# Preparation stage of a convolution and feed-forward kernel: fc1_w read first in two halves, W1's products ahead of other small work, two Gram groups ahead of the long-convolution kernels

### Which function is being tuned?

```python
def cond(u, length, log_dt, C, log_A_real, A_imag, D):   # u = x, 64 x 64 x 1024
    mask = arange(L) < length[:, None]
    u_m = u * mask[:, None, :]
    dtA = (-exp(log_A_real) + 1j * A_imag) * exp(log_dt)[:, None]
    Cs = (C[..., 0] + 1j * C[..., 1]) * (exp(dtA) - 1.0) / A
    K = 2.0 * einsum('hn,hnl->hl', Cs, exp(dtA[:, :, None] * arange(L))).real
    y = irfft(rfft(u_m, 2 * L) * rfft(K, 2 * L))[..., :L] + u_m * D[:, None]
    return y * mask[:, None, :]

def ffn(h, gate_w, up_w, down_w, fc1_w, fc2_w, expert_w, ln_gamma, ln_beta):
    routing = top_k(h @ gate_w, 2)[0].sum(-1)
    shared = relu(h @ up_w) ** 2 @ down_w
    routed = (((h @ fc1_w) @ expert_w) * routing) @ fc2_w
    return layernorm(shared + routed, ln_gamma, ln_beta)

out = x + ffn(cond(x, ...), ...)
```

### Which lines change?

fc1_w is read in two halves of four row groups at the very start of SyncE's queue; the seven small reads that stood ahead of it are issued by ScalarE. The transposes take the first half's row groups first. TensorE runs the first two products of W1 ahead of the transposes of z, and the column sums of up_w are spread later. ScalarE's squares of up_w follow the same order, four of them behind the decays' exponentials and four behind its copies of the kernels. Gram groups 0 and 1 are both ahead of the kernels' products. GpSimd's first mask of x waits until the tables are ready.

```diff
--- before.py
+++ after.py
@@ -228,7 +228,8 @@
         norms_ps = misc[:, 320:322]
         sk_ps = w1_sum[:, 0:H]
 
-        fc1_in, expert_in, cond_in, gate_in, d_in = map(sem, ("fc1_in", "expert_in", "cond_in", "gate_in", "d_in"))
+        expert_in, cond_in, gate_in, d_in = map(sem, ("expert_in", "cond_in", "gate_in", "d_in"))
+        fc1_in = [sem(f"fc1_in{k}") for k in range(2)]
         up_in = [sem(f"up_in{k}") for k in range(KT)]
         norm_in = [sem(f"norm_in{k}") for k in range(6)]
         consts, consts_a = sem("consts"), sem("consts_a")
@@ -266,14 +267,9 @@
 
         @block.sync
         def _(sp):
-            sp.dma_start(logs[:, 0:N], log_A_real).then_inc(cond_in, 16)
-            sp.dma_start(logs[:, N:N + 1], log_dt.rearrange("(h o) -> h o", o=1)).then_inc(cond_in, 16)
-            sp.dma_start(C_sb, C.rearrange("h n c -> h (n c)")).then_inc(cond_in, 16)
-            sp.dma_start(aim, A_imag).then_inc(cond_in, 16)
-            for j in range(2):
-                sp.dma_start(len_i[j * B:j * B + B, :], itok.rearrange("(b o) -> b o", o=1)).then_inc(len_in, 16)
-            sp.dma_start(len_row, itok.rearrange("(o b) -> o b", o=1).to_broadcast([P, B])).then_inc(len_in, 16)
-            sp.dma_start(fc1_sb, fc1_w.rearrange("(c p) m -> p c m", p=P)).then_inc(fc1_in, 16)
+            for k in range(2):
+                sp.dma_start(fc1_sb[:, 4 * k:4 * k + 4, :], fc1_w.rearrange("(c p) m -> p c m", p=P)[:, 4 * k:4 * k + 4, :]
+                             ).then_inc(fc1_in[k], 16)
             sp.dma_start(expert_sb, expert_w.rearrange("(c p) m -> p c m", p=P)).then_inc(expert_in, 16)
             for k in range(KT):
                 for half in range(2):
@@ -323,19 +319,27 @@
             pool.iota(position, pattern=[[P, KT], [0, B]], base=0, channel_multiplier=1).then_inc(iotas, 1)
             pool.wait_ge(masks_ready, 1)
             pool.wait_ge(x_in, 32)
+            pool.wait_ge(tables, 2)
             pool.tensor_tensor(x0, x0, x_mask[:, :], ALU.mult).then_inc(x_masked, 1)
             pool.wait_ge(k_split, 1)
             store_k(pool, 0, k_hi, k_hi_out)
 
         @block.scalar
         def _(act):
+            act.dma_start(logs[:, 0:N], log_A_real).then_inc(cond_in, 16)
+            act.dma_start(logs[:, N:N + 1], log_dt.rearrange("(h o) -> h o", o=1)).then_inc(cond_in, 16)
+            act.dma_start(C_sb, C.rearrange("h n c -> h (n c)")).then_inc(cond_in, 16)
+            act.dma_start(aim, A_imag).then_inc(cond_in, 16)
+            for j in range(2):
+                act.dma_start(len_i[j * B:j * B + B, :], itok.rearrange("(b o) -> b o", o=1)).then_inc(len_in, 16)
+            act.dma_start(len_row, itok.rearrange("(o b) -> o b", o=1).to_broadcast([P, B])).then_inc(len_in, 16)
             act.wait_ge(sines_asked, 1)
             act.activation(sin_w, turns, ACT.Sin, scale=TWO_PI).then_inc(sines_done, 1)
             act.activation(sin_h, fhalf, ACT.Sin, scale=TWO_PI).then_inc(sines_done, 1)
 
             for u in range(8):
                 act.wait_ge(ring_full, u + 1)
-                act.activation(fc1T[:, u // 2, u % 2 * 512:u % 2 * 512 + 512], ring[:, u % 2, :],
+                act.activation(fc1T[:, u % 4, u // 4 * 512:u // 4 * 512 + 512], ring[:, u % 2, :],
                                ACT.Copy).then_inc(ring_free, 1)
 
             def sine(n, t, **shift):
@@ -360,23 +364,33 @@
                 act.activation(w1_raw[:, :, :, k, :].rearrange("p w h m -> p h w m"),
                                ring[:, u % 2, :].rearrange("p (h w m) -> p h w m", h=2, w=2),
                                ACT.Copy).then_inc(ring_free, 1)
+
+            def up_squares(k):
                 up_square(2 * k)
                 up_square(2 * k + 1)
 
             w1_chunk(0)
+            up_squares(0)
             w1_chunk(1)
+            w1_chunk(2)
+            up_squares(1)
             act.wait_ge(pad_ready, 3)
             sine(1, b0, bias=half)
-            w1_chunk(2)
+            w1_chunk(3)
+            up_squares(2)
+            w1_chunk(4)
             sine(2, b3)
-            w1_chunk(3)
+            up_squares(3)
+            w1_chunk(5)
             sine(3, b4, bias=quarter_turn)
+            w1_chunk(6)
             act.wait_ge(decay_asked, 1)
             act.activation(b1, b1, ACT.Exp).then_inc(table_done, 1)
             act.wait_ge(table_asked, 4)
             act.activation(b2, b2, ACT.Exp).then_inc(table_done, 1)
-            for k in range(4, KT):
-                w1_chunk(k)
+            w1_chunk(7)
+            up_squares(4)
+            up_squares(5)
             for g in range(4):
                 u = 16 + g
                 act.wait_ge(ring_full, u + 1)
@@ -384,6 +398,8 @@
                     rows = slice(R * i, R * i + R)
                     ins = act.activation(kf[rows, 4 * g:4 * g + 4, :], own_block(u, i), ACT.Copy)
                 ins.then_inc(ring_free, 1)
+            up_squares(6)
+            up_squares(7)
             act.wait_ge(k_scaled, 1)
             act.activation(k_hi, k_sc, ACT.Copy).then_inc(k_split, 1)
             act.wait_ge(tau_ready, 1)
@@ -401,13 +417,14 @@
         @block.tensor
         def _(pe):
             pe.wait_ge(consts, 5)
-            pe.wait_ge(fc1_in, 16)
             for u in range(8):
+                if u % 4 == 0:
+                    pe.wait_ge(fc1_in[u // 4], 16)
                 if u >= 2:
                     pe.wait_ge(ring_free, u - 1)
                 for k in range(4):
-                    c = u % 2 * 4 + k
-                    ins = pe.transpose(ring[:, u % 2, k * P:k * P + P], fc1_sb[:, c, u // 2 * P:u // 2 * P + P], id32)
+                    c = u // 4 * 4 + k
+                    ins = pe.transpose(ring[:, u % 2, k * P:k * P + P], fc1_sb[:, c, u % 4 * P:u % 4 * P + P], id32)
                 ins.then_inc(ring_full, 1)
             pe.wait_ge(expert_in, 16)
             pe.wait_ge(ring_free, 8)
@@ -424,21 +441,42 @@
                                     start=(j < 2), stop=(j >= 2 * KT - 2))
                 ins.then_inc(up_sq_used, 1)
 
-            pe.wait_ge(z_ready, 1)
-            for z in range(4):
-                ins = pe.transpose(z_ps[:, z, :], z_rows[:, z, :], id32[0:H, 0:H])
-            ins.then_inc(z_turned, 1)
-            for k in range(KT):
+            def w1_product(k):
                 u = 8 + k
                 pe.wait_ge(ring_free, u - 1)
                 for c in range(CL):
                     ins = pe.matmul(ring[:, u % 2, :], fc1T[:, c, k * P:k * P + P], expert_sb[:, c, :],
                                     start=(c == 0), stop=(c == CL - 1))
                 ins.then_inc(ring_full, 1)
-                if k:
-                    w1_colsum(k - 1)
-                    up_colsum(2 * k - 2)
-                    up_colsum(2 * k - 1)
+
+            def up_colsums(k):
+                up_colsum(2 * k)
+                up_colsum(2 * k + 1)
+
+            w1_product(0)
+            w1_product(1)
+            pe.wait_ge(z_ready, 1)
+            for z in range(4):
+                ins = pe.transpose(z_ps[:, z, :], z_rows[:, z, :], id32[0:H, 0:H])
+            ins.then_inc(z_turned, 1)
+            w1_colsum(0)
+            w1_product(2)
+            w1_colsum(1)
+            up_colsums(0)
+            w1_product(3)
+            w1_colsum(2)
+            up_colsums(1)
+            w1_product(4)
+            w1_colsum(3)
+            w1_product(5)
+            w1_colsum(4)
+            up_colsums(2)
+            w1_product(6)
+            w1_colsum(5)
+            up_colsums(3)
+            w1_product(7)
+            w1_colsum(6)
+            w1_colsum(7)
 
             def gram(n):
 
@@ -454,6 +492,9 @@
 
             pe.wait_ge(z_read, 1)
             gram(0)
+            gram(1)
+            up_colsums(4)
+            up_colsums(5)
             pe.wait_ge(tables, 2)
             for g in range(4):
                 u = 16 + g
@@ -465,13 +506,11 @@
                     ins = pe.matmul(ring[:, u % 2, k * P:k * P + P], b3[:, h, :].rearrange("p h r -> p (h r)"),
                                     b0[:, h, :].rearrange("p h r -> p (h r)"), start=True, stop=True)
                 ins.then_inc(ring_full, 1)
-                if g == 0:
-                    w1_colsum(KT - 1)
-            up_colsum(2 * KT - 2)
-            up_colsum(2 * KT - 1)
             pe.wait_ge(sums_in, 1)
             pe.matmul(sk_ps, ones32[:, :], abs_own, start=True, stop=True).then_inc(sums_out, 1)
-            for n in range(1, 2 + KT):
+            up_colsums(6)
+            up_colsums(7)
+            for n in range(2, 2 + KT):
                 gram(n)
             pe.wait_ge(diag_summed, 1)
             pe.matmul(norms_ps, ones32[:, :], row_sums, start=True, stop=True)
```

### What did one profiled run look like?

How to read it: one execution, slowest core, us unless ns; L and a number is a source line. 1 busy time by engine, 2 the same in 40 slices (tenths; PEclk the granted TensorE clock), 3 DMA queues, 4 the chain that set the end, 5 groups by cost and what they waited for, 6 DMA issues and landing times. The chain is left out here.

```text
span 2032.2 us, 31724 instructions
## 1 busy us (share of the span) xinstructions
PE 1832.6 (90%) x13418; PEld 1236.2 (61%) x13418; DVE 1221.7 (60%) x2015; ACT 692.4 (34%) x822; POOL 279.2 (14%) x218
## 2 busy tenths in 40 slices
PE   6658967899999999999999999999999999999991
PEld 3436853457855686558855785568655885578640
DVE  8598876656843486436843695448743694358404
ACT  4453654223432234213522244214421252223301
POOL 0111000100311121110211121110211021111101
PEclk9878987899999999999999999999999999999996
DMA  9656669778766476656665677657665676646642
GB/s 255 228 171 219 203 225 312 228 242 303 244 218 207 160 266 222 193 185 233 227 203 183 235 239 230 179 193 249 219 193 176 224 236 215 207 182 223 249 156 72
DMA packets 121038, 437.13 MB, mean 215 GB/s; under 512 B 13760, under 2 KB 40448, under 8 KB 94016
## 3 DMA queue, kind: packets, MB, share of 16 engines
q1 hardware_dynamic: 96448, 385.55, 54.6%
q10 hardware_dynamic: 24320, 49.42, 10.1%
q0 software_dynamic: 128, 0.13, 0.0%
HBM read 381.29 MB, written 53.77 MB: 214 GB/s over the span
## 5 line engine op out<-in xcount | busy, mean ns | idle before, releaser
L1530 PE MATMUL banks<-arena 128*128 128x512 f16 x3360 | 763.9, 384 | 28.6 <-DMA arena<-weight_stream 28.6
L1498 PE MATMUL banks<-arena 128*128 128x256 f16 x5880 | 651.6, 273 | 23.6 <-DVE arena L1719 19.5
L1498 PEld LDWEIGHTS banks<-arena 128*128 128x128 f16 x5880 | 573.2, 98 | 99.5 <-DVE arena L1719 17.5
L1530 PEld LDWEIGHTS banks<-arena 128*128 128x128 f16 x3360 | 324.9, 99 | 401.6 <-DMA arena<-weight_stream 29.2
L1036 POOL TENSOR_TENSOR arena<-arena 128x256 f32<-128x256 f32 x128 | 135.3, 1086 | 678.0 <-DMA arena<-in_x 654.4
L1832 DVE TENSOR_TENSOR arena<-banks,arena 128x512 f32<-128x512 f32 x80 | 55.2, 690 | 285.4 <-PE banks L1530 285.4
L1763 DVE TENSOR_TENSOR arena<-arena 128x768 f16<-128x768 f32 (+1 forms) x160 | 193.0, 1247 | 15.3 <-ACT arena L1231 8.3
L1719 DVE TENSOR_TENSOR arena<-banks,arena 128x512 f32<-128x512 f32 x175 | 120.6, 689 | 97.4 <-PE banks L1498 91.4
L1401 PE MATMUL wide_bank<-arena 128*128 128x512 f16 (+7 forms) x1344 | 175.4, 288 | 2.1 <-ACT arena L1077 2.1
L1401 PEld LDWEIGHTS wide_bank<-arena 128*128 128x128 f16 x1344 | 118.7, 98 | 70.7 <-ACT arena L1077 2.6
L1015 POOL TENSOR_TENSOR arena<-arena 128x512 f16<-128x512 f32 (+1 forms) x34 | 57.3, 1688 | 687.9 <-ACT arena L1112 341.0
(11 more groups left out here) (228 smaller groups left out, 1506.7 us busy)
## 6 DMA issues: line engine op xcount, KB each, us to landing
arena<-weight_stream SPq DMA_DIRECT2D x210, 1280.0 KB, 6.0
arena<-k_padded ACTq DMA_DIRECT2D x64, 512.0 KB, 6.2
arena<-in_x SPq DMA_DIRECT2D x68, 256.0 KB, 4.9
arena<-in_L_ffn_down_w SPq DMA_DIRECT2D x16, 1024.0 KB, 6.9
out<-arena SPq DMA_DIRECT2D x64, 256.0 KB, 3.5
arena<-in_x ACTq DMA_DIRECT2D x60, 256.0 KB, 6.9
weight_stream<-arena SPq DMA_DIRECT2D x30, 512.0 KB, 3.5
arena<-in_L_ffn_up_w SPq DMA_DIRECT2D x26, 512.0 KB, 7.3
```

Source lines behind the costliest of these rows:

```text
L1498: ins = pe.matmul(o, wt[:, a, k, :], ops[:, A_OP[i], m, k, :], start=(i < 3 and k == j == 0), stop=(k == 3 and j == 2), skip_group_check=True)
L1530: ins = pe.matmul(o, hops[:, u, A_OP[i], a, g * P:g * P + P], wt[:, m, :], start=(i < 3 and u == n == 0), stop=(u == UNITS - 1 and n == 2) ...
```

### How fast was the old version?

| | before |
|---|---|
| median of 3 runs | 2023.38 us (2023.11 to 2026.52) |
| the profiled execution: time, span | 2033.97 us, 2032.2 us |
| granted TensorE clock, mean | 0.956 |
| busy share of the span: TensorE, VectorE, ScalarE, GpSimd | 90%, 60%, 34%, 14% |
| DMA traffic | 437.13 MB, mean 215 GB/s |

### What was expected?

The stream of seven down_w reads, gated by Gram groups, was taken to end the preparation; a landing and two groups after 73 us put the last Gram group near 81.5, 6.3 us earlier, giving 2017.1 us, range 2013.5 to 2020.8.

### Did it help?

The edit hardly moved the run time (-0.23%).

| | before | after |
|---|---|---|
| median | 2023.72 us of 14 runs (2020.43 to 2027.77) | 2020.62 us of 14 runs (2014.84 to 2028.60) |
| ratio to before, 95% interval | | 0.9977 [0.9968, 0.9987], so by the ratio 4.65 us less (2.6 to 6.5) |
| main's first read of x is issued at | 98.55 us | 95.26 us |
| granted TensorE clock, mean | 0.956 | 0.963 |

The account below looks back on a forecast made before the run.

Parts of the forecast that it names:

- Direction and place: Whole kernel: the change acts in the preparation alone, 6.3 us less, and nothing in the main part changes.
- the forecast's own 81.5: End of the preparation: the last Gram group starts near 81.5 us, some 6.3 us earlier than 87.72.
- fc1_w first lets W1 start 5 to 7 us earlier: Preparation, TensorE: transposes end near 17.5 to 19 us, W1's products start 5 to 7 us before 24.58.
- the unlikely way to a slower end: Small reads beside fc1_w's land late, z's transposes slip over 8 us: about 2028 us; slower by over 0.2% had chance 0.05.
- W1 ends at 54 to 57 us: Preparation, TensorE: earlier start and column sums and squares taken out from between the products end W1 near 54 to 57.
- the low rate: TensorE, W1's first two products: at this rate they take up to 10.06 us, now ahead of z's transposes.
- z's transposes late, tables at 62 to 63.5 us: VectorE starts its tables near 28 to 29 us, not 24.76; tables at 62 to 63.5 against 60.0.
- The kernels' products start near 63.5 us: TensorE held the kernels until 67.3 us before; now they start near 63.5 and end near 67.5, against 71.4.
- The last reads wait for Gram group 2: Group 8's read waits for Gram group 2, behind kernels, their sums and up_w's last squares: near 73 us.

### Why was the forecast right, and which of its terms were not?

**The main cause.** The change is a gain and a loss added up. The gain is fc1_w in two halves together with the new order of work: with the small reads put back ahead of fc1_w and all else as changed, the main part started at 89.37 us against 98.55 before, 9.18 us earlier. The loss is that the small reads, on which VectorE's first instruction hangs, are now moved beside the large ones and land late (9.25 us instead of 4.69): in the changed kernel the main part started at 95.26 us, 5.89 later than with the small reads put back. Of these, 3.45 us are the late transposes of z, 1.38 a lower TensorE clock under two Gram groups, whose cause is open, and 1.06 were not traced. The reads' part of the change alone (fc1_w first in two halves, the small reads issued by ScalarE), on the old order of work, made the main part start 3.83 us later than before (102.38) and the kernel slower, ratio 1.0037 [1.0022, 1.0052]. What was left is 3.29 us in the preparation, and 4.65 us (2.6 to 6.5) in the measured time. The 9.18 us come from one profile each; in the measured time the same variant gained 5.3 us (2.6 to 8.1). How the gain divides between the two halves of fc1_w and the order of the products was not tried; in the traces the transposes then started 3.80 us earlier than before (11.78 against 15.58) and W1's products 5.64 (18.94 against 24.58).

**Direction and place.** The forecast was a shorter preparation and an unchanged main part, 6.3 us less; measured were 4.65 us less. It held in direction and in that the main part stayed as it was. The size was too high: of the 6.3 us expected in the preparation (by the forecast's own 81.5 and the 87.72 of before it is 6.2) the profile shows 3.29. The median, 2020.62 us, lies just inside the forecast's range, whose upper end was 2020.8.

**fc1_w first lets W1 start 5 to 7 us earlier: mis-sized, measured 2.19.** The step put ScalarE's first copy at 11 us, from the time of its sines before, though the small reads that feed the sines were being moved beside the 2 MB of fc1_w and the large reads behind it. VectorE's first instruction then started at 9.25 us instead of 4.75, the sines at 15.09 instead of 10.60, and TensorE waited 7.35 us for ScalarE with fc1_w's first half already used. With fc1_w held back until these reads had landed, VectorE started at 4.62 us, though they were still issued by ScalarE. The effect repeats: the first sine started at 14.93 to 15.20 us in the four kernels with the small reads beside the large ones, and at 10.46 to 10.60 in the three others. The forecast had this lateness only as the unlikely way to a slower end.

That the issuing engine does not keep transfers apart is told in the Trainium skill, page "DMA: Bandwidth & Descriptors", section "Issuing engines are not separate DMA queues": transfers run on the same 16 engines and interleave, whichever engine issued them. The traces agree: a 16 KB read took 2.1 us to land ahead of fc1_w and 4.6 to 6.4 us beside it.

**W1 ends at 54 to 57 us: right, 55.4, but by two errors against each other, which is luck.** The start was 3 to 5 us later than forecast, but the first two products took 7.10 us instead of the 10.06 of before. Before, the granted clock from 24 to 30 us was 0.50 (1.2 GHz) and rose only after that; after, it was 1.00 (2.4 GHz) from 22 to 30 us. The forecast had kept the low rate. The new order goes with the higher one: in the five kernels with these two products ahead of z's transposes TensorE had stood 0.73 us before them and they took 7.10 to 7.11 us; in the two with z's transposes ahead it had waited 1.87 and 6.82 us for VectorE just before, and they took 10.06 and 8.74 us.

**z's transposes late, tables at 62 to 63.5 us: right, 62.84.** VectorE began on them at 30.01 us, behind the forecast's 28 to 29, and the reason was in part another than the two products in front: VectorE was ready with z at 28.3 us instead of 23.8 and then waited only 1.19 us for TensorE. With the small reads in time the tables were ready at 59.38 us, earlier than the 60.02 of before, in spite of the two products in front, which then took 7.11 us.

**The kernels' products start near 63.5 us: mis-sized, measured 65.62.** The forecast had no idle time of TensorE here. It stood 3.22 us for a square of W1 that ScalarE took up only behind two exponentials, and the Grams behind it ran 3.38 us, at a granted clock of 0.72. With that column sum moved behind the Grams they took 2.00 us and the kernels' products started at 63.38. With the small reads put back the same idle time was followed by Grams at the full clock, and there the kernels' products came 1.6 us sooner after the column sum. So by an estimate from these profiles most of the 2.1 us missed here is the clock, and its cause is open.

**The last reads wait for Gram group 2: right, and it decided how little arrived.** The read of Gram group 8 may be asked for when Gram group 2 has been used. SyncE waited 14.1 us for that and the DMA engines stood from 70 to 76 us. Forecast near 73 us, it came near 76.3: 2.1 us of this from the kernels' late start. The rest, 1.2 us, was not separated; in that stretch TensorE waited 1.97 us for VectorE's sums over the kernels and 0.77 us for ScalarE's last squares of up_w, at a granted clock of 0.74. From there to the last Gram group the forecast had 8.5 us, and 8.9 were measured. So the seven reads began 10.1 us earlier and the last Gram group 2.5 us earlier, at 85.22 instead of the forecast 81.5. With the small reads put back these reads even began 1.80 us later than in the changed kernel, and the last Gram group started 5.42 us earlier. With Gram groups 2 and 3 moved ahead, the gap closed and the main part started at 91.70 us.

### What carries over to other kernels?

When a large read is moved to the front, ask which small reads it passes and what first instruction hangs on them: here a second issuing queue did not keep them quick, but asking for the large read about 4 us after them did. When a stream of reads is gated by the release of its buffers, an earlier start of the stream gives nothing beyond the free buffers; follow the work that releases the next one, in the engine's order. Read such a change at the boundary of the stage that it touches: the intervals of the total time were 4 to 6 us wide here. But one profile is one sample, as the next section shows, so lean on a wait or a release that repeats from kernel to kernel.

### What did the hardware show that was not expected?

The granted clock of TensorE was not a matter of the idle time before it alone. After an idle time of 3.2 us in each, the 32 Gram products of 128 columns took 3.38 us in the changed kernel and 3.62 us with fc1_w held back, and 2.00 us with the small reads put back first. The granted clock over these stretches was 0.72 (59 to 65 us), 0.50 (57 to 61 us) and 1.00 (55 to 60 us). In the kernel before, a wait of only 1.87 us stood ahead of z's transposes, and the clock was 0.50 from 24 to 30 us. Here the clock moved a boundary by some 1.5 us, so a difference of that size between single profiles shows no cause by itself.

The clock also went with the order of work, which nobody had counted on: the first two products of W1 took 7.10 us where 0.73 us of idle time stood before them, and 10.06 us behind the wait for z.
